# One half-width dt·x product, doubled by transfers, and a by-lane copy of x, in a four-direction selective scan on eight cores

## The chip, the cores and the metric

One Trainium2 chip, 8 cores, one program; each core computes one image of the batch and the cores exchange nothing in the part of the kernel that is spoken of here. The metric is the device time in microseconds of the slowest core. Engine names: PE is TensorE (PEld its weight loads), DVE VectorE, ACT ScalarE, POOL GpSimd, SP SyncE, which issues most of the transfers.

## The reference, cut to what matters

Layer 0 is a two-dimensional selective scan. For each of K = 4 directions k over L = 64·64 = 4096 positions, D_INNER = 192 channels d and 16 states n:

```
xs  = [x0, x1, reversed x0, reversed x1]          # x by rows, x by columns
dt  = softplus(dt_projs(...) + bias)              # [k, d, L]
B,C = x_proj(xs)                                  # [k, 16, L] each
h   = h * exp(dt * A) + (dt * x) * B              # step by step along L
y   = sum_n h * C   +   x * Ds                    # the "D x" term
```

The four y are turned back to rows and added, normalised, gated and projected; a layer of attention and a feed-forward follow. The change is in the scan and in the stage before it.

## The kernel before, in words

Three stages follow each other, each a block with a barrier at its end; SyncE waits for the outstanding stores before the barrier.

**phase1** makes x (convolution and silu), B and C (`rows`) and dt (`dts`) and stores them to DRAM. VectorE runs six of nine convolution taps (L276), ScalarE takes each result twice, by rows (L310) and by columns (L313), takes B and C (L319, L321), and at the end twelve softplus passes (L341). SyncE stores xs by rows (L206), rows (L209 to L214), xs by columns (L211) and two parts of dts (L218); the last six stores of dts go out on ScalarE's queue (L347, L353).

**phase2** is the scan. The work is 16 steps (direction by segment of SEG = 1024 positions; directions in the order 0, 1, 3, 2, the last two backwards) of DB = 3 tiles of DW = 64 channels: TILES = 48, counted X. A tile holds 64 channels twice on the 128 partitions, since a partition is (ni, channel) with NI = 2 of the 16 states. So a tile has eight units (`np`, two states each), in two quads of four, or four pairs of two units. Per tile:

- SyncE loads dt twice into dt2 (`load_dt`, L577) and x twice into x2 (`load_x`, L585), once a step the rows B broadcast (`load_reps`, L597, 16 transfers of 256 KB) and C (`load_ccol`, L609), stores y (`store_y`, L620) and in backward steps loads the forward y again (`load_yprev`, L631). All of these go through SyncE's one queue in the order that the loop over X writes, waits included.
- GpSimd makes dtx = dt·x, 128×1024 (`make_dtx`, L669), and for each pair u = dtx·B, 128×2048 (`make_u`, L680); after each second pair it copies four columns of state (`keep_states`, L688). make_dtx(X + 1) stands between pairs j = 2 and j = 3 of tile X. u has a ring of UP = 3 pairs.
- ScalarE makes exp(dt·A) for each unit into a two-deep PSUM tile dA (`decay`, L753), copies the transposed h to SBUF (`take_transposed`, L759) and takes the finished y (`take_y`, L764).
- VectorE runs one scan of 128×1024 per unit (L728), with dA from PSUM and u from SBUF, and eight builds of the matrix D of C per step (`build_d`, L710), all in the step's first tile.
- TensorE transposes h (L810), multiplies with D and adds into ybank (L823). `start_y` begins a tile's ybank: in the first four steps with D x (L797), in backward steps with yprev (L791).

`start_y` takes x in 32 small matmuls, eight banks by four lanes m, because ybank has on partition 32m + i the position 32i + 4b + m of bank b:

```
for b in range(BANKS):
    for m in range(4):
        last = nc.tensor.matmul(ybank[m * TB:(m + 1) * TB, b * DW:(b + 1) * DW],
                                x2[0:DW, X % DT_RING, 4 * b + m:SEG:TB], keep["d_diag"][:, db, :], ...)
```

**phase3** does the norms, the attention and the feed-forward.

Of the kernel before, what the change touches and what calls it, by code (L numbers as in the profile page):

```python
# [5 lines left out]
FP32 = mybir.dt.float32  # L6
# [74 lines left out]
def phase1(nc, a, xs, rows, dts, keep):  # L81
# [9 lines left out]
    with ctx:  # L91
# [35 lines left out]
        by_cols = keep["arena"][0:HALF, L:3 * L].rearrange("p (t l) -> p t l", t=CT)  # L127
        HL = L // 2
# [18 lines left out]
        proj_out = sem("p1_proj_out")  # L147
        conv_mm = sem("p1_conv_mm")
# [45 lines left out]
        def _(sp):  # L194
# [25 lines left out]
            sp.wait_ge(cols_stored, 16 * CT)  # L220
            sp.wait_ge(stored, 16 * (UNITS + NSEG + 1 + 2))
# [59 lines left out]
        def _(act):  # L281
# [33 lines left out]

            def take_rows(e):
# [43 lines left out]
            for j in range(UNITS):  # L360
# [115 lines left out]
def phase2(nc, xs, rows, dts, ytok, keep):  # L476
# [15 lines left out]
    DT_RING = 3  # L492
    REP_RING = 6
# [23 lines left out]
    with ctx:  # L517
        sb, ps, sem = memory(nc, ctx)
        dt2 = sb("dt2", [128, DT_RING, SEG])
        x2 = sb("x2", [128, DT_RING, SEG])  # L520
# [9 lines left out]
        yprev = sb("yprev", [128, 2, CH])  # L530
        dA = ps("dA", [128, 2, SEG])
# [5 lines left out]
        x_loaded = [sem(f"x_loaded_{n}") for n in range(DT_RING)]  # L537
# [4 lines left out]
        dtx_done = [sem(f"dtx_done_{n}") for n in range(DB)]  # L542
# [17 lines left out]
        def _(sp):  # L560
            def tokens(step):
                return ds(segment(step) * SEG, SEG)

            def load_dt(X):
                step, db = divmod(X, DB)
# [9 lines left out]
                first = direction(step) // 2 * DI + db * DW  # L575
                for ni in range(NI):
                    sp.dma_start(dt2[ni * DW:(ni + 1) * DW, X % DT_RING, :], dts[direction(step) % 2, first:first + DW, tokens(step)]  # L577
                                 ).then_inc(dt_loaded[X % DT_RING], 16)
# [934 lines left out]
```

## Time and profile before

| | us |
|---|---|
| median of 3 runs (1389.25 to 1393.37) | 1392.88 |
| the profiled execution's own time | 1388.92 |
| its span, slowest core | 1387.1 |
| its other cores' spans | 1375.2 to 1384.4 |
| busy: DVE / POOL / PE / ACT | 1118.0 / 1045.0 / 990.1 / 958.6 |

Busy time over the whole span hides the stages: phase1 fills the first 145 us, phase2 reaches from there to about 1197 us, phase3 takes the rest. A share of the span is therefore no answer to what bounds a stage; the rows below are mostly from single stretches. The execution's time is 1.8 us over the span and 4.0 us under the median of the runs.

### The profile page before, as it was taken

What the parts mean: (1) busy time and instruction counts of PE and PEld (TensorE: products, weight loads), DVE (VectorE), ACT (ScalarE), POOL (GpSimd) and SP (SyncE); (2) the same over time, 40 slices, a digit from 0 to 9 for tenths busy, and PEclk for the clock granted to TensorE, in tenths of its full rate; (3) what the DMA queues carried; (4) which work ended last, traced back from release to release, by engine and by line L of the source; (5) the groups of instructions that cost most, each with busy time, mean ns of one, the idle gap of its engine ahead of it and who ended that gap; (6) DMA issues with size and microseconds to landing.
All of it is one profiled execution on the core that took longest, in us unless ns stands there. A gap on an engine that the chain in (4) does not pass through costs nothing. (4 is left out here: it accounts for less than half of the span.)

```text
span 1387.1 us, 39393 instructions; the slowest of 8 cores (1375.2 to 1387.1 us)
## 1 busy us (share of the span) xinstructions
PE 990.1 (71%) x16926; PEld 740.7 (53%) x16926; DVE 1118.0 (81%) x991; ACT 958.6 (69%) x1375; POOL 1045.0 (75%) x372
## 2 busy tenths in 40 slices
PE   5984027786887777687777877787787877565675
PEld 2331026675776666565666656566666656323364
DVE  3870059999999999999999999999899999225677
ACT  2447028797888888797888879788888879331124
POOL 0000059999999999999999999999999999024204
PEclk9998568999999999999999999999998999765766
DMA  3129976656547474756667675767757650570001
GB/s 70 45 61 296 264 172 149 151 117 141 133 108 156 119 166 106 160 121 134 142 122 157 141 159 140 176 130 151 154 116 159 140 126 13 109 149 0 1 1 46
DMA packets 140692, 173.41 MB, mean 125 GB/s; under 512 B 98694, under 2 KB 108646, under 8 KB 139238
## 3 DMA queue, kind: packets, MB, share of 16 engines
q1 hardware_dynamic: 139654, 160.41, 52.0%
q10 hardware_dynamic: 864, 10.49, 2.4%
q8 instruction: 133, 2.18, 0.7%
q14 instruction: 41, 0.34, 0.1%
HBM read 135.71 MB, written 35.13 MB: 123 GB/s over the span
## 5 line engine op out<-in xcount | busy, mean ns | idle before, releaser
L680 POOL TENSOR_TENSOR u<-dtx,reps 128x2048 f32<-128x2048 f32 x192 | 878.2, 4619 | 11.8 <-DMA reps<-rows 11.8
L728 DVE TENSOR_TENSOR_SCAN arena<-dA,state,u 128x1024 f32<-128x1024 f32 x288 | 657.0, 2332 | 34.5 <-POOL u L680 30.2
L810 PE MATMUL pT<-ident,arena 128*128 128x128 f32 x3072 | 480.9, 304 | 150.3 <-ACT hT L759 80.4
L753 ACT ACTIVATE dA<-dt,Aneg 128x1024 f32<-128x1024 f32 x384 | 431.3, 1123 | 180.3 <-DVE arena L728 148.5
L810 PEld LDWEIGHTS pT<-ident,arena 128*128 128x128 f32 x3072 | 404.2, 197 | 216.8 <-ACT hT L759 108.6
L759 ACT ACTIVATE hT<-pT 128x512 f32<-128x512 f32 x768 | 417.2, 594 | 29.1 <-PE pT L810 27.9
L823 PE MATMUL ybank<-hT,arena 128*32 128x64 f32 x12288 | 281.3, 228 | 130.2 <-ACT hT L759 105.1
L823 PEld LDWEIGHTS ybank<-hT,arena 128*32 128x32 f32 x12288 | 202.9, 113 | 199.4 <-ACT hT L759 138.0
L728 DVE TENSOR_TENSOR_SCAN arena<-dA,u 128x1024 f32<-128x1024 f32 x96 | 214.1, 2272 | 62.9 <-POOL u L680 58.8
L669 POOL TENSOR_TENSOR dtx<-dt,x 128x1024 f32<-128x1024 f32 x48 | 116.0, 2417 | 171.9 <-DMA x<-xs 171.9
L710 DVE TENSOR_TENSOR arena<-pmask,ccol 128x512 f32<-128x512 f32 x128 | 80.7, 671 | 0.0
L993 POOL TENSOR_TENSOR p_gate<-p_gate,p_aff 96x1024 f32<-96x1024 f32 x8 | 19.0, 2377 | 57.5 <-ACT p_aff L1119 57.5
L410 PE MATMUL p_pconv<-p_early,p_diag 96*96 96x512 f32 x96 | 45.9, 632 | 4.4 <-ACT arena L313 4.4
L1263 POOL TENSOR_TENSOR p_ob<-p_o,b2q 128x384 f16<-128x384 f16 x8 | 8.0, 1004 | 54.0 <-ACT p_o L1368 53.6
L983 POOL TENSOR_TENSOR arena<-arena 128x768 f32<-128x768 f32 x8 | 14.3, 1802 | 43.4 <-DMA arena<-ytok 43.4
L276 DVE SCALAR_TENSOR_TENSOR p_conv<-p_early,p_taps,p_conv 96x1024 f32<-96x1024 f32 x32 | 41.0, 1281 | 1.1
L1140 PE MATMUL p_pz<-p_xin,w_z 96*96 96x512 f32 x32 | 25.7, 979 | 21.5 <-DMA p_xin<-in_xT 21.5
L1149 PE MATMUL p_pnorm<-ident,p_yn 128*96 128x128 f32 x64 | 15.4, 422 | 33.9 <-DVE p_yn L1027 26.9
L732 DVE COPY pmask<-mask 128x32 f32<-128x32 f32 x1 | 0.2, 195 | 45.8 <-PEq L91 45.8
L410 PEld LDWEIGHTS p_pconv<-p_early,p_diag 96*96 96x96 f32 x96 | 16.3, 172 | 33.2 <-issue 33.2
L791 PE MATMUL ybank<-yprev,ident 128*128 128x512 f32 x48 | 29.5, 700 | 3.9 <-ACT yout L764 3.8
L1149 PEld LDWEIGHTS p_pnorm<-ident,p_yn 128*96 128x96 f32 x64 | 11.6, 196 | 38.4 <-DVE p_yn L1027 32.6
(138 smaller groups left out, 595.8 us busy)
## 6 DMA issues: line engine op xcount, KB each, us to landing
reps<-rows SPq DMA_DIRECT2D x256, 256.0 KB, 8.1
dt<-dts SPq DMA_DIRECT2D x96, 256.0 KB, 4.7
x<-xs SPq DMA_DIRECT2D x96, 256.0 KB, 4.8
ytok<-yout SPq DMA_DIRECT2D x192, 64.0 KB, 3.5
dts<-arena ACTq DMA_DIRECT2D x4, 2048.0 KB, 28.7
yprev<-ytok SPq DMA_DIRECT2D x96, 64.0 KB, 3.6
xs<-p_by_rows SPq DMA_DIRECT2D x8, 384.0 KB, 3.0
xs<-arena SPq DMA_DIRECT2D x2, 1536.0 KB, 12.9
```

Of the source, the lines that this page charges most:

```text
L276: nc.vector.scalar_tensor_tensor(result, window(t, c, tap, SR), taps[:, t, tap:tap + 1], source, ALU.mult, ALU.add).then_inc(tapped, 1)
L410: last = nc.tensor.matmul(pconv[0:HALF, j % 2, half * CH:(half + 1) * CH], diag[:, t, tap, :], window(t, 2 * c + half, tap, CR), start=(ta ...
L669: nc.gpsimd.tensor_tensor(dtx2[:, X % 2, :], dt2[:, X % DT_RING, :], x2[:, X % DT_RING, :], ALU.mult).then_inc(dtx_done[X % DB], 1)
L680: nc.gpsimd.tensor_tensor(u[:, P % UP, :, :], dtx2[:, X % 2, :].unsqueeze(1).broadcast_to([128, 2, SEG]), reps[:, rep_slot(step, j), :, :] ...
L710: nc.vector.tensor_tensor(D[:, g, part * PT:(part + 1) * PT, :, :], pmask[:, 0:TB].unsqueeze(1).unsqueeze(1).broadcast_to([128, PT, NI, TB ...
L728: nc.vector.tensor_tensor_scan(h[:, G % HQ, np, turn], dA[:, U % 2, turn], u[:, U // 2 % UP, U % 2, turn], state[:, col:col + 1] if step % ...
L753: nc.scalar.activation(dA[:, U % 2, :], dt2[:, X % DT_RING, :], ACT.Exp, scale=keep["Aneg"][:, col:col + 1]).then_inc(exp_done, 1)
L759: nc.scalar.activation(hT[:, n % HT_RING, :], pT[:, n % 2, :], ACT.Copy).then_inc(hT_done, 1)
L791: nc.tensor.matmul(ybank[:, :], keep["ident"][:, :], yprev[:, X % 2, :], start=True, stop=True).then_inc(y_started, 1)
L810: last = nc.tensor.transpose(pT[:, n % 2, m * 128:(m + 1) * 128], quad[:, 4 * b + m:NP * SEG:TB], keep["ident"][:, :])
L823: last = nc.tensor.matmul(ybank[m * TB:(m + 1) * TB, b * DW:(b + 1) * DW], D[:, g, b * 4 + m, ni, :], hT[:, n % HT_RING, m * 128 + ni * DW ...
L1149: last = nc.tensor.transpose(pnorm[:, t, j * 128:(j + 1) * 128], yn[:, e % 2, j, t * HALF:(t + 1) * HALF], keep["ident"][:, :])
```

## The change

1. In phase1 a second copy of the rows' x is made, by lanes: `take_lanes(j)` on ScalarE reads the 96×1024 piece of by_rows as (i r) and writes it as (r i), r = 32 lanes, and SyncE stores it to a new DRAM tensor `lanes`, eight pieces in all. It is queued in SyncE's loop between the stores of xs; the take of the softplus pass n = 4, which overwrites by_lanes, waits for those stores, and so does the end of the stage.
2. In phase2 `start_y` of the first four steps reads x_tile, one 64×1024 load from lanes (which shares its memory with yprev), and does one matmul per bank in place of four.
3. dt·x is made once per channel. `load_pack` brings dt and x of a tile in halves, positions 0 to 511 on partitions 0 to 63 and 512 to 1023 on partitions 64 to 127, so `make_dtx` is 128×512. `double_dtx` then copies each half to both halves of the partitions of dtx2 by transfers, SBUF to SBUF. Tiles 0 and 1 (DIRECT = 2) are still made the old way, full width (`make_dtx_first`). dt2 is still loaded twice, for the decays. x2 goes.
4. make_dtx(X + 2) now stands after pair j = 1 of tile X; the first u of a tile waits for the doubled transfers.
5. reps are loaded with 8 transfers of 512 KB per step in place of 16 of 256 KB.
6. SyncE's order per iteration X: double_dtx(X + 1), load_dt(X + 2), store_y(X − 2), load_pack(X + 3), load_yprev(X + 1), ccol and reps, load_x(X + 1) (first four steps alone).

The core of the diff:

```
 phase1, SyncE, in the loop over c and t
+                    sp.wait_ge(laned, c * CT + t + 1)
+                    sp.dma_start(lanes[t * HALF:(t + 1) * HALF, c * SEG:(c + 1) * SEG], by_lanes[t][:, c * SEG:(c + 1) * SEG]).then_inc(lanes_stored, 16)
...
+            sp.wait_ge(lanes_stored, 16 * UNITS)
 phase1, ScalarE
+            def take_lanes(j):
+                c, t = divmod(j, CT)
+                act.wait_ge(silu_rows, j + 1)
+                part = slice(c * SEG, (c + 1) * SEG)
+                nc.scalar.activation(by_lanes[t][:, part].rearrange("p (r i) -> p r i", r=TB),
+                                     by_rows[:, t, part].rearrange("p (i r) -> p r i", r=TB), ACT.Copy).then_inc(laned, 1)
...
+                if n == 4:
+                    act.wait_ge(lanes_stored, 16 * UNITS)
...
                 if j == BEHIND + 4:
                     take_low(0)
+                take_lanes(j)
 phase2, SyncE
             def load_dt(X):
-                if X >= DT_RING:
-                    sp.wait_ge(exp_done, (X - DT_RING + 1) * NG * NP)
-                    sp.wait_ge(dtx_done[(X - DT_RING) % DB], (X - DT_RING) // DB + 1)
+                need(sp, exp_done, (X - DT_RING + 1) * NG * NP)
+                if DT_RING <= X < DT_RING + DIRECT:
+                    sp.wait_ge(dtx_first, X - DT_RING + 1)
...
+            def load_pack(X):
...
+                slot = (X - DIRECT) % PACK_RING
+                old = X - PACK_RING
+                if old >= DIRECT:
+                    sp.wait_ge(dtx_loaded[old % 2], 64 * (old // 2))
+                for half in range(2):
+                    part = slice(half * DW, (half + 1) * DW)
+                    sp.dma_start(dtp[part, slot, :], source(dts, X, half * CH, CH)).then_inc(pack_loaded[slot], 16)
+                    sp.dma_start(xp[part, slot, :], source(xs, X, half * CH, CH)).then_inc(pack_loaded[slot], 16)
+
+            def double_dtx(X):
+                sp.wait_ge(dtx_packed, X - DIRECT + 1)
+                need(sp, u_done, (X - 1) * 4)
+                for half in range(2):
+                    product = xp[half * DW:(half + 1) * DW, (X - DIRECT) % PACK_RING, :]
+                    for ni in range(NI):
+                        sp.dma_start(dtx2[ni * DW:(ni + 1) * DW, X % 2, half * CH:(half + 1) * CH], product).then_inc(dtx_loaded[X % 2], 16)
 
             def load_x(X):
                 step, db = divmod(X, DB)
-                if X >= DT_RING:
-                    sp.wait_ge(y_started, X - DT_RING + 1)
-                for ni in range(NI):
-                    sp.dma_start(x2[ni * DW:(ni + 1) * DW, X % DT_RING, :], xs[direction(step) % 2, db * DW:(db + 1) * DW, tokens(step)]
-                                 ).then_inc(x_loaded[X % DT_RING], 16)
+                if step >= NSEG:
+                    return
+                need(sp, y_started, X)
+                sp.dma_start(x_tile, lanes[db * DW:(db + 1) * DW, ds(segment(step) * SEG, SEG)]).then_inc(x_loaded, 16)
...
             load_dt(0)
-            load_x(0)
+            load_x_first(0)
...
             load_dt(1)
-            load_x(1)
+            load_x_first(1)
+            load_x(0)
+            load_pack(2)
             for X in range(TILES + 2):
                 step, db = divmod(X, DB)
+                if DIRECT <= X + 1 < TILES:
+                    double_dtx(X + 1)
                 if X + 2 < TILES:
                     load_dt(X + 2)
                 if X >= 2:
                     store_y(X - 2)
-                if X + 2 < TILES:
-                    load_x(X + 2)
+                if X + 3 < TILES:
+                    load_pack(X + 3)
...
+                if X + 1 < TILES:
+                    load_x(X + 1)
 phase2, GpSimd
             def make_dtx(X):
-                pool.wait_ge(dt_loaded[X % DT_RING], 32 * (X // DT_RING + 1))
-                pool.wait_ge(x_loaded[X % DT_RING], 32 * (X // DT_RING + 1))
-                need(pool, u_done, (X - 1) * 4)
-                nc.gpsimd.tensor_tensor(dtx2[:, X % 2, :], dt2[:, X % DT_RING, :], x2[:, X % DT_RING, :], ALU.mult
-                                        ).then_inc(dtx_done[X % DB], 1)
+                slot = (X - DIRECT) % PACK_RING
+                pool.wait_ge(pack_loaded[slot], 64 * ((X - DIRECT) // PACK_RING + 1))
+                nc.gpsimd.tensor_tensor(xp[:, slot, :], dtp[:, slot, :], xp[:, slot, :], ALU.mult).then_inc(dtx_packed, 1)
...
-                if j == 0:
-                    pool.wait_ge(dtx_done[db], step + 1)
+                if j == 0 and X < DIRECT:
+                    pool.wait_ge(dtx_first, X + 1)
+                if j == 0 and X >= DIRECT:
+                    pool.wait_ge(dtx_loaded[X % 2], 64 * (X // 2))
...
-                if j == 2 and X + 1 < TILES:
-                    make_dtx(X + 1)
+                if j == 2 and X + 1 < DIRECT:
+                    make_dtx_first(X + 1)
+                if j == 1 and X + 2 < TILES:
+                    make_dtx(X + 2)
 phase2, TensorE, start_y
                 for b in range(BANKS):
-                    for m in range(4):
-                        last = nc.tensor.matmul(ybank[m * TB:(m + 1) * TB, b * DW:(b + 1) * DW],
-                                                x2[0:DW, X % DT_RING, 4 * b + m:SEG:TB], keep["d_diag"][:, db, :],
-                                                start=(b == 0), stop=True, skip_group_check=True)
+                    last = nc.tensor.matmul(ybank[:, b * DW:(b + 1) * DW], x_tile[:, b * 128:(b + 1) * 128],
+                                            keep["d_diag"][:, db, :], start=(b == 0), stop=True, skip_group_check=True)
```

## Rows read from the trace of the kernel before

**Rows 1.** The span in 40 slices, page part 2: GpSimd's busy tenths.
```profile
POOL 0000059999999999999999999999999999024204
```
**Rows 2.** A step, by windows: us; PE, PEld, DVE, ACT, POOL busy; clock, DMA share, GB/s.
```profile
998.00:1060.00 62.00, 48.86 (x956) 38.72 (x952) 58.87 (x33) 51.79 (x75) 62.00 (x22) 0.94 0.68 148
```
**Rows 3.** Waits in 230 to 1180 us: who waited for whom, us, times, longest.
```profile
ACT dA L753 <- DVE arena L728: 114.1, 104, 2.6
...
DVE arena L728 <- POOL u L680: 44.5, 30, 2.4
...
DVE arena L728 <- ACT dA L753: 1.5, 2, 1.3
```
**Rows 4.** GpSimd in order of time, steady part and last tile: start us, us, line.
```profile
242.48 2.44 POOL L669 TENSOR_TENSOR dtx<-dt,x 128x1024 f32<-128x1024 f32 x1
...
1154.13 2.48 POOL L669 TENSOR_TENSOR dtx<-dt,x 128x1024 f32<-128x1024 f32 x1
1156.46 9.20 POOL L680 TENSOR_TENSOR u<-dtx,reps 128x2048 f32<-128x2048 f32 x2
...
1174.88 4.65 POOL L680 TENSOR_TENSOR u<-dtx,reps 128x2048 f32<-128x2048 f32 x1
```
**Rows 5.** Groups of instructions by line: busy us, mean ns.
```profile
L983 POOL TENSOR_TENSOR arena<-arena 128x768 f32<-128x768 f32 x8 | 14.3, 1802 | 43.4 <-DMA arena<-ytok 43.4
...
L1266 POOL TENSOR_TENSOR p_res<-p_ob,p_t 128x384 f32<-128x384 f16 x8 | 8.5, 1064 | 0.6
```
**Rows 6.** VectorE in order of time, a step's last tiles, the next step's builds.
```profile
832.02 18.03 DVE L728 TENSOR_TENSOR_SCAN arena<-dA,state,u 128x1024 f32<-128x1024 f32 x8
850.49 18.50 DVE L728 TENSOR_TENSOR_SCAN arena<-dA,state,u 128x1024 f32<-128x1024 f32 x8 [0.45 <-POOL u L680]
...
878.17 1.26 DVE L710 TENSOR_TENSOR arena<-pmask,ccol 128x512 f32<-128x512 f32 x2
879.35 2.34 DVE L728 TENSOR_TENSOR_SCAN arena<-dA,state,u 128x1024 f32<-128x1024 f32 x1
```
**Rows 7.** GpSimd's start in phase2, in order of time.
```profile
184.61 4.50 POOL L680 TENSOR_TENSOR u<-dtx,reps 128x2048 f32<-128x2048 f32 x1 [4.80 <-DMA reps<-rows]
...
201.12 2.38 POOL L669 TENSOR_TENSOR dtx<-dt,x 128x1024 f32<-128x1024 f32 x1 [4.32 <-DMA x<-xs]
203.45 9.00 POOL L680 TENSOR_TENSOR u<-dtx,reps 128x2048 f32<-128x2048 f32 x2
```
**Rows 8.** SyncE's issues at that start, and the landing of the 194.50 pair.
```profile
194.50 1.24 SPq L585 DMA_DIRECT2D x<-xs  x2
...
DMA to landing us min/median/max: 7.1/8.2/9.3
```
**Rows 9.** ScalarE in order of time: the last silu by columns of phase1.
```profile
100.34 1.10 ACT L313 ACTIVATE arena<-p_pconv,p_cbias 96x1024 f32<-96x1024 f32 x1
```
**Rows 10.** Windows of phase1's end, columns as in Rows 2.
```profile
100.00:105.00 5.00, 4.51 (x7) 1.91 (x8) 0.00 (x0) 4.92 (x7) 0.00 (x0) 0.66 0.27 79
...
110.00:120.00 10.00, 5.70 (x40) 1.56 (x40) 0.00 (x0) 10.00 (x7) 0.00 (x0) 1.00 1.00 303
```
**Rows 11.** SyncE's queue, 690 to 938 us (four backward steps): its waits.
```profile
SPq L577 <- ACT dA L753: 56.1, 11, 10.9
SPq L631 <- DMA ytok<-yout: 11.8, 8, 5.3
```
**Rows 12.** SyncE's issues in a backward step, in order of time.
```profile
851.25 1.12 SPq L577 DMA_DIRECT2D dt<-dts  x2
852.42 2.56 SPq L620 DMA_DIRECT2D ytok<-yout  x4
855.02 1.26 SPq L585 DMA_DIRECT2D x<-xs  x2
856.38 3.33 SPq L631 DMA_DIRECT2D yprev<-ytok  x4
859.75 6.83 SPq L597 DMA_DIRECT2D reps<-rows  x8
```

More of the change, by code:

```diff
@@ L78, in kept_tiles, with phase1 @@
     }
-def phase1(nc, a, xs, rows, dts, keep):
+def phase1(nc, a, xs, lanes, rows, dts, keep):
     PE_TAPS = 3
@@ L127, in phase1 @@
         by_cols = keep["arena"][0:HALF, L:3 * L].rearrange("p (t l) -> p t l", t=CT)
+        by_lanes = [keep["arena"][0:HALF, 3 * L:4 * L], keep["arena"][0:HALF, 0:L]]
         HL = L // 2
@@ L473, in _, with phase2 @@
                 project_dt(n)
-def phase2(nc, xs, rows, dts, ytok, keep):
+def phase2(nc, xs, lanes, rows, dts, ytok, keep):
     STEPS = NK * NSEG
@@ L492, in phase2 @@
     DT_RING = 3
+    PACK_RING = 3
+    DIRECT = 2
     REP_RING = 6
@@ L530, in phase2 @@
         yprev = sb("yprev", [128, 2, CH])
+        x_tile = yprev[0:DW, :, :].rearrange("p a t -> p (a t)")
         dA = ps("dA", [128, 2, SEG])
@@ L536, in phase2 @@
         dt_loaded = [sem(f"dt_loaded_{n}") for n in range(DT_RING)]
-        x_loaded = [sem(f"x_loaded_{n}") for n in range(DT_RING)]
+        x_loaded = sem("x_loaded")
+        x_first_loaded = [sem(f"x_first_loaded_{n}") for n in range(DIRECT)]
+        pack_loaded = [sem(f"pack_loaded_{n}") for n in range(PACK_RING)]
+        dtx_loaded = [sem("dtx_loaded_even"), sem("dtx_loaded_odd")]
         rep_loaded = [sem(f"rep_loaded_{n}") for n in range(REP_RING)]
@@ L541, in phase2 @@
         y_stored = [sem("y_stored_even"), sem("y_stored_odd")]
-        dtx_done = [sem(f"dtx_done_{n}") for n in range(DB)]
+        dtx_first = sem("dtx_first")
+        dtx_packed = sem("dtx_packed")
         u_done = sem("u_done")
@@ L593, in load_reps @@
                     sp.wait_ge(u_done, (old_step * DB + DB - 1) * 4 + old_j + 1)
-                for m in range(2):
-                    for ni in range(NI):
-                        row = (k // 2) * 2 * NSTATE + (2 * j + m) * NI + ni
-                        sp.dma_start(reps[ni * DW:(ni + 1) * DW, rep_slot(step, j), m, :],
-                                     rows[k % 2, row:row + 1, tokens(step)].broadcast_to([DW, SEG])
-                                     ).then_inc(rep_loaded[rep_slot(step, j)], 16)
+                for ni in range(NI):
+                    row = (k // 2) * 2 * NSTATE + 2 * j * NI + ni
+                    sp.dma_start(reps[ni * DW:(ni + 1) * DW, rep_slot(step, j), :, :],
+                                 rows[k % 2, row:row + NI + 1:NI, tokens(step)].unsqueeze(0).broadcast_to([DW, 2, SEG])
+                                 ).then_inc(rep_loaded[rep_slot(step, j)], 16)
             def load_ccol(step):
@@ L605, in load_ccol @@
                 first = (k // 2) * 2 * NSTATE + NSTATE
-                source = rows[k % 2, first:first + NSTATE, tokens(step)].rearrange("(g n m) (i r) -> n i g m r", g=NG, m=NI, r=TB)
+                columns = rows[k % 2, first:first + NSTATE, tokens(step)].rearrange("(g n m) (i r) -> n i g m r", g=NG, m=NI, r=TB)
                 for np in range(NP):
                     for g in range(NG):
-                        sp.dma_start(ccol[np * TB:(np + 1) * TB, step % 2, g, :, :], source[np, :, g]).then_inc(ccol_loaded[step % 2], 16)
+                        sp.dma_start(ccol[np * TB:(np + 1) * TB, step % 2, g, :, :], columns[np, :, g]).then_inc(ccol_loaded[step % 2], 16)
             def y_place(X):
@@ L688, in keep_states @@
                 nc.gpsimd.tensor_copy(state[:, first:first + NP], h[:, G % HQ, :, end]).then_inc(kept, 1)
-            make_dtx(0)
+            make_dtx_first(0)
             for P in range(PAIRS):
@@ L1439, in build @@
         keep = kept_tiles(sb, sem)
-        phase1(nc, a, xs, rows, dts, keep)
-        phase2(nc, xs, rows, dts, ytok, keep)
+        phase1(nc, a, xs, lanes, rows, dts, keep)
+        phase2(nc, xs, lanes, rows, dts, ytok, keep)
         x1 = sb("x1", [C + 1, L])
```

30 lines of the change are left out of this document (21 added, 9 removed).

## The prediction

> **What bounds the kernel now.** I read the 40 slices first, then windows of one step, the waits, and then each engine in order of time. The slices show GpSimd at nine tenths or more in every slice of the scan [rows 1]. The window of one step makes it exact: of 62.00 us GpSimd is busy 62.00, VectorE 58.87, ScalarE 51.79, and the transfers take 0.68 of the 16 engines' time [rows 2]. So GpSimd never waits there, and the waits agree: VectorE waits 44.5 us for GpSimd's u, 1.5 us for ScalarE; ScalarE waits 114.1 us for VectorE [rows 3]. Anything taken off GpSimd shortens the scan until the next engine is full; the window says that this is VectorE, 3.13 us per step behind.
>
> From the first dtx after 230 us (242.48) to the last (1154.13) there are 45 of them, 44 tiles apart: 911.65 / 44 = 20.72 us per tile [rows 4]. Of that dtx takes 2.33 us, from its start to the next u (1154.13 to 1156.46).
>
> **The change, part by part.**
>
> *The half-width product.* No row has a 128×512 product on GpSimd. From below, half of dtx's 2.33 is 1.17 us. From above, the products of 768 and 384 columns last 1.80 and 1.06 us [rows 5]; on the line between them 512 gives 1.06 + 128/384 × 0.74 = 1.31 us. I take the middle, 1.24 us. A tile falls by 2.33 − 1.24 = 1.09, to 19.63 us.
>
> *What VectorE allows.* Eight scans take 850.49 − 0.45 − 832.02 = 18.02 us without a wait, 2.25 each; two builds take 879.35 − 878.17 = 1.18 us [rows 6]. A step needs 24 × 2.25 + 8 × 0.59 = 58.8 us, 19.6 per tile. The two engines end up level: 58.9 us per step on GpSimd, 58.8 on VectorE. Inside a step they are not: VectorE spends 22.7 us on the first tile, with the builds, and 18.0 on the others, so it falls 3.1 us behind and regains it. The ring of u, three pairs, holds some 13 us, so this fits. I charge 2 us for the meeting of two full engines, between 0 and 25; the upper end is the second rival below. That ScalarE and TensorE keep up with scans one after the other is seen in the 18.03 us of eight scans with no wait [rows 6].
>
> *The body.* Before, GpSimd runs from the u at 203.45 to 1174.88 + 4.65 = 1179.53 [rows 4, 7], with 46 dtx in it: 107.2 us. After, this stretch holds 45 half products (tiles 3 to 47): 55.8 us. Minus 51.4 us; at the bounds 1.17 and 1.31, 54.6 and 48.3.
>
> *The start of the scan.* Here the change costs. Before, u of pair 1 ends at 189.1, pair 2 follows, and GpSimd waits until 201.12 for x of tile 1; the u of pair 3 starts at 203.45 [rows 7]. Now make_dtx(2) stands after pair 1, ahead of pair 2 on GpSimd, and waits for load_pack(2), queued behind dt, x of tile 1 and one x_tile load. Its place in SyncE's queue is about that of the x pair issued from 194.50, which takes up to 9.3 us to land, 203.8 [rows 8]; with one more issue ahead I take 204.3. Then 1.24 of product, 4.5 of pair 2, 2.33 of dtx_first(1): pair 3 starts at 212.4. Plus 9.0 us; 6 if the pack lands with x at 201.1, 13 if it lands 4 us later. VectorE, which waits for pair 2, cannot hide this.
>
> *Phase1.* Eight lane copies on ScalarE, one per unit; all but the last stand in ScalarE's waits for VectorE's taps. The last stands after the silu at 100.34 [rows 9], ahead of the remaining rows and the twelve softplus passes that feed the last stores. Silu by columns writes SBUF at a stride in 1.10 us; I charge 1.05. The eight stores move 3 MB more; the transfers are at 0.27 of their time at 100 to 105 us, but full from 110 on [rows 10], so only the last piece, 0.39 MB at 303 GB/s = 1.3 us, may be paid. Sum 2.0 us, between 0 and 3.7. On SyncE the lane stores are queued ahead of the stores of rows and columns; that is the same microsecond, not another.
>
> No row shows ScalarE reading SBUF at a stride. The Trainium skill ("SBUF — State Buffer", Door 1: The DMA port swizzle) says that each access that crosses to a new 16-byte line pays a penalty, and the lane copy reads every 32nd float. By it, at an estimated double duration, phase1 would grow by another microsecond, and the sum by as much.
>
> *D x in one matmul per bank.* Twelve tiles lose three matmuls of four. TensorE waits for ScalarE, not the other way round, so I cost and credit nothing. The new load_x waits on SyncE for the previous tile's start_y; double_dtx and load_dt stand behind it, and they have most of a tile.
>
> *SyncE's queue.* The wait for u of the last tile (double_dtx) now stands first; behind it are load_dt, the y stores, load_pack, yprev, ccol and reps. double_dtx(X + 1) goes out when tile X − 1's u are done and is needed one tile, 19.6 us, later; four issues (2.6 us at the y stores' rate) and a landing of up to 9.3 leave 7 us. In a backward step SyncE waits (56.1 + 11.8)/4 = 17 us of 62.1, so it issues for 45 [rows 11]. The change takes off x, 3 × 1.26, and half of the reps issues, two groups of eight a step at 6.83, if an issue of double size costs the same, and adds 24 issues at 2.56 per four, 15.4 [rows 12]: 50 to 57 us of 58.9. It fits, narrowly.
>
> *Sum.* −51.4 + 9.0 + 2.0 + 2 = −38.4 us. Against the profiled execution's 1388.92 that is 1350.5; it stood 4.0 us under the median of the runs, from which it would be 1354.5. I say **1352**.
>
> **The rivals.**
>
> *SyncE's queue becomes the bound (slower).* If the fuller queue makes issues dearer, at the yprev price (3.33 per four) for y stores, packs and doubled transfers too, a backward step costs 45 − 3.8 + 20.0 + 2.3 = 63.5 us with unchanged reps, and SyncE, not GpSimd, sets the step: GpSimd then waits at each tile's first u for dtx_loaded. It decides from 58.9 us on and loses against before from 62.1. At 4.0 per four for doubled transfers, packs, y stores and yprev alike, a step is 45 − 3.8 + 24.0 + 6.3 = 71.5 us: eight backward steps lose 8 × 9.4 = 75, eight forward ones still win 8 × 3.3 = 26, plus 13: about 1450; at 66 us, 1407. Against it: SyncE waits 17 us per step today.
>
> *VectorE's chain binds with small waits (faster, less).* VectorE has had 3 us of idle time per step; with none, each hiccup of ScalarE or TensorE counts. At 0.5 us a tile, 48 tiles: 24 us, 1374.
>
> *The doubled transfers land late (no change).* If they hold GpSimd for 0.83 us at the first u of each of 46 tiles, the 38.4 us are given back: 1389 to 1393. The landings leave 7 us, so this needs a much fuller queue.
>
> That the product isn't shortened can't be: GpSimd's durations fall with the columns [rows 5].
>
> **How the numbers follow.** Forecast 0.70 (its own range 1340 to 1364, the bounds of its terms, VectorE's apart); VectorE's chain 0.13; SyncE's queue 0.11; late transfers 0.06. About 0.3% (4 us) is what a measurement of this kernel can tell from no change. The case of late transfers lies half within that, half above: same 0.03, slower 0.11 + 0.03 = 0.14, faster 0.83. Range: the forecast with some margin below and VectorE's case with its own spread above, 1337 to 1382; this leaves out the last two cases, 0.17.
>
> **What would show it.** Right: dtx of 128×512 at 1.2 to 1.3 us, a tile at 19.6 to 19.8; VectorE's wait for u under 20 us in the scan; GpSimd's third u at 206 to 208; a first pair 3 near 214. Wrong: GpSimd idle before the first u of tiles, released by dtx's transfers (SyncE or landing late); SyncE with no waits in a backward step; VectorE waiting for dA; a lane copy of 2 us and more.

## The result, and the profile after

The changed kernel takes 1386.74 us (median of 20 runs, 1376.21 to 1396.08), the kernel before on the same chip 1392.16 (20 runs): ratio 0.9962, 95% interval 0.9947 to 0.9977, or 5.4 us faster. The forecast was 38.4 us. The profiled execution took 1382.66 us, its span 1380.9. For the runs below, medians count every execution, while the ratios leave out the one in ten of F2, of H1 and of H4 that was in a slower state.

The slices of the page, GpSimd and the transfers (against [rows 1]):

```profile
POOL 0000029999998899999989999999999999124204
...
DMA  3239996878787878778768889778887761570001
```

GpSimd's row has eights inside the scan, where it had none. By windows (columns as in [rows 2]): the scan without its ends, one stretch of 62 us that is not full, one that is:

```profile
240.00:1130.00 890.00, 702.89 (x14234) 576.01 (x14222) 852.76 (x467) 756.38 (x1094) 860.25 (x309) 0.95 0.79 172
...
310.00:372.00 62.00, 47.83 (x922) 40.22 (x920) 55.56 (x31) 47.63 (x71) 55.29 (x20) 0.89 0.79 164
...
510.00:572.00 62.00, 46.87 (x1038) 38.71 (x1036) 62.00 (x34) 55.32 (x81) 62.00 (x24) 1.00 0.78 172
```

From 510 to 572 both engines are busy all the time, as the prediction had it. From 310 to 372 both stand, VectorE for 6.4 us, GpSimd for 6.7. The window 240 to 1130 of the kernel before has GpSimd at 890.00 of 890 and the transfers at 0.65; the granted clock of TensorE is 0.95 in both, so it is not what differs:

```profile
240.00:1130.00 890.00, 691.95 (x14410) 564.58 (x14408) 840.97 (x458) 746.15 (x1073) 890.00 (x302) 0.95 0.65 141
```

Who waits for whom, 230 to 1180 us (against [rows 3]; the first block is the changed kernel, the second the kernel before):

```profile
ACT dA L816 <- DVE arena L791: 64.3, 70, 1.4
...
ACT hT L822 <- PE pT L871: 57.1, 55, 5.7
...
PE ybank L884 <- issue: 45.9, 22, 5.1
POOL u L741 <- DVE arena L791: 22.3, 15, 5.0
DVE arena L791 <- ACT dA L816: 22.0, 11, 4.2
...
POOL u L741 <- DMA reps<-rows: 4.1, 1, 4.1
...
POOL u L741 <- DMA dtx<-xp: 3.2, 1, 3.2
```

```profile
ACT hT L759 <- PE pT L810: 22.8, 48, 1.1
PE ybank L823 <- issue: 20.2, 11, 3.4
```

VectorE's 44.5 us of waits for u are gone; it now waits 22.0 us for ScalarE's dA, GpSimd waits 22.3 us for VectorE to free a u, ScalarE 57.1 us for transposes (22.8 before), and TensorE stands 45.9 us for "issue", for nothing that the profile can name (20.2 before, core by core 3.5 to 31.1; now 23.7 to 50.8). Only 7.3 us of GpSimd's waits are for transfers directly.

GpSimd's start and its last product (against [rows 4, 7]), in order of time:

```profile
188.72 4.49 POOL L741 TENSOR_TENSOR u<-dtx,reps 128x2048 f32<-128x2048 f32 x1 [6.17 <-DMA reps<-rows]
208.82 1.26 POOL L729 TENSOR_TENSOR xp<-dtp,xp 128x512 f32<-128x512 f32 x1 [15.61 <-DMA xp<-xs]
210.05 4.52 POOL L741 TENSOR_TENSOR u<-dtx,reps 128x2048 f32<-128x2048 f32 x1
214.53 2.33 POOL L724 TENSOR_TENSOR dtx<-dt,dtx 128x1024 f32<-128x1024 f32 x1
216.83 9.03 POOL L741 TENSOR_TENSOR u<-dtx,reps 128x2048 f32<-128x2048 f32 x2
...
1166.69 4.60 POOL L741 TENSOR_TENSOR u<-dtx,reps 128x2048 f32<-128x2048 f32 x1
```

The half product takes 210.05 − 208.82 = 1.23 us to the next start. The account of the two profiled executions closes with that. Pair 3 starts at 216.83 and not at 203.45: +13.4. The stretch from there to the end of the last u has 45 half products for 46 whole ones, −51.4. GpSimd stands in it for 22.3 + 4.1 + 3.2 = 29.6 us, where it stood for none. Sum −8.4; measured, the last u ends at 1171.29 and not at 1179.53, −8.2. What follows it takes 209.6 and not 207.6 us, +2.0: −6.2, and the spans differ by 6.2. So the saving is there in full, and over four fifths of it go to a late start and to waits that did not exist.

The metric is the slowest of eight cores, and the cores now differ more. In the mean of the eight cores of these two executions the span falls by 12.5 us, from 1381.6 to 1369.2: GpSimd's work from pair 3 to the last u −51.2, the start +12.6, idle time +22.9, what follows +3.2. Among the eight cores of the changed kernel idle time goes from 13.1 to 29.7 us and the span from 1357.5 to 1380.9, and the two rise together (correlation 0.88). Over its 20 runs the slowest core lies on average 15.0 us above the mean core; in the runs of the kernel before whose cores are on record (four chips) it is 6.4 to 7.7. So some 8 us of what was lost, by estimate, is the spread of the cores.

The lane copies, by line (ns: least, median, most):

```profile
L327 ACT ACTIVATE arena<-p_by_rows x8: 1957/2023/2062, 44.3 to 102.4; 96x1024 f32<-96x1024 f32 x8
```

They take 2.02 us, where 1.05 was charged and "2 us and more" was named as a sign against.

**One stall, followed through.** TensorE's weight loads, ScalarE, VectorE and GpSimd in order of time (start us, us, then idle time before it and its releaser):

```profile
356.70 0.74 PEld L871 LDWEIGHTS pT<-ident,arena 128*128 128x128 f32 x6
360.73 0.39 PEld L871 LDWEIGHTS pT<-ident,arena 128*128 128x128 f32 x2 [3.28 <-issue]
...
361.56 0.60 ACT L822 ACTIVATE hT<-pT 128x512 f32<-128x512 f32 x1 [3.51 <-PE pT L871]
362.05 1.12 ACT L816 ACTIVATE dA<-dt,Aneg 128x1024 f32<-128x1024 f32 x1
...
363.27 9.07 DVE L791 TENSOR_TENSOR_SCAN arena<-dA,state,u 128x1024 f32<-128x1024 f32 x4 [2.47 <-ACT dA L816]
...
361.08 4.57 POOL L741 TENSOR_TENSOR u<-dtx,reps 128x2048 f32<-128x2048 f32 x1
368.01 4.54 POOL L741 TENSOR_TENSOR u<-dtx,reps 128x2048 f32<-128x2048 f32 x1 [2.35 <-DVE arena L791]
```

TensorE stops inside a group of eight weight loads of one line, with no semaphore between the sixth and the seventh. ScalarE runs its program in order, so the next exponential stands behind the copy of the late transpose; VectorE has no dA; GpSimd has filled its three pairs and waits for one to come free. The stop costs more than its length: the granted clock is 1.00 from 350 to 357, 0.50 from 358 to 364 (1.2 of 2.4 GHz) and 0.98 from 364 to 371, and the six weight loads from 360.73 take 1.25 us where the six before the stop took 0.74. What TensorE stops for is in the transfers of 356 to 361 us:

```profile
q1 hardware_dynamic: 304, 0.90, 97.2%
q8 instruction: 1, 0.02, 1.4%
```

One packet of the queue "instruction" of 16 KB; by the trace's records it starts at 357.99 and takes 1.13 us, and TensorE goes on 1.6 us after it has landed. Over the run the queue has

```profile
q8 instruction: 129, 2.11, 0.7%
```

129 packets for 16350 matmuls and as many weight loads of TensorE, a block of 256 instructions each (2 × 16350 / 256 = 128; the kernel before, with 2 × 16926, has 133, and G1 below, with 2 × 10302, has 81). Most of the long stops lie whole multiples of 127 to 128 weight loads apart; with their matmuls these are a block of instructions. The packet goes over the 16 engines that the data took for 97.2% of these 5 us; when the block is asked for, the profile does not show.

This is counted over all eight cores of each run: stops of the weight loads over 0.9 us, between 230 and 1130 us, that end 1.2 to 1.75 us after a packet of this queue has landed; beside them GpSimd's idle time between 240 and 1130 and the span (all three means of a core, from the one profiled execution), and the run's median less that of the kernel before on the same chip. The profiled execution is not always near the median: F1's and I1's is the slowest of four, F3's, G1's and I4's the fastest.

```
                                      late blocks   GpSimd idle   mean span   time against before
before                                    25.1 us          0 us      1381.6             0
E1    before, half the product            29.4 us        5.3 us      1337.4         -40.2
E2    before, more transfers              30.5 us        1.3 us      1385.4          +1.2
E5    E1 and more transfers               42.1 us       13.2 us      1347.6         -35.5
I3    before, loads of B spread           29.4 us        1.0 us      1384.5          -0.8
after                                     47.6 us       22.8 us      1369.2          -5.4
E3    after, rows B not loaded             4.5 us          0 us      1345.5         -40.9
F1    after, earlier start                58.9 us       37.1 us      1376.6         -10.2
F3    after, loads of B spread            37.7 us       14.4 us      1363.4         -17.8
H2    F1 and F3                           33.3 us       10.8 us      1347.8         -29.1
G1    after, half of the y sums            5.9 us       13.6 us      1358.0         -22.8
I2    H2, half of the y sums               7.1 us        9.5 us      1346.3         -37.2
F2    after without the lanes             68.6 us       38.7 us      1386.1         +12.2
H4    F2, block ends moved by half        45.6 us       25.4 us      1370.4          -2.8
H1    after, block ends moved by half     50.3 us       21.2 us      1366.3         -13.1
I1    H2, block ends moved by half        47.9 us       15.3 us      1354.9         -22.7
I4    H2, moved by a quarter              39.7 us       12.8 us      1352.6         -22.1
```

The kernel before has 25 us of late blocks and loses nothing by them: its GpSimd is the bound and works on. That was the cover.

### The profile page after: what moved, and what is told of

Same layout as the page of the kernel before. It is cut to its first block and busy times, and to the rows that moved or that the text cites. A ratio compares the mean times of both kernels' runs of the same rounds, so it can differ in the third digit from the quotient of the medians.

```text
span 1380.9 us, 38376 instructions; the slowest of 8 cores (1357.5 to 1380.9 us)
## 1 busy us (share of the span) xinstructions
PE 991.9 (72%) x16350; PEld 744.7 (54%) x16350; DVE 1112.3 (81%) x991; ACT 969.6 (70%) x1383; POOL 994.6 (72%) x372
## 5 line engine op out<-in xcount | busy, mean ns | idle before, releaser
L741 POOL TENSOR_TENSOR u<-dtx,reps 128x2048 f32<-128x2048 f32 x192 | 878.7, 4590 | 40.0 <-DVE arena L791 22.3
L724 POOL TENSOR_TENSOR dtx<-dt,dtx 128x1024 f32<-128x1024 f32 x2 | 4.7, 2337 | 170.2 <-DMA dtx<-xs 170.2
L729 POOL TENSOR_TENSOR xp<-dtp,xp 128x512 f32<-128x512 f32 x46 | 59.8, 1301 | 15.6 <-DMA xp<-xs 15.6
L427 PE MATMUL p_pconv<-p_early,p_diag 96*96 96x512 f32 x96 | 45.9, 633 | 4.4 <-ACT arena L320 4.4
L827 ACT ACTIVATE yout<-ybank 128x512 f32<-128x512 f32 x48 | 28.1, 584 | 8.1 <-PE ybank L884 8.1
```

Of the source, the lines that this page charges most:

```text
L427: last = nc.tensor.matmul(pconv[0:HALF, j % 2, half * CH:(half + 1) * CH], diag[:, t, tap, :], window(t, 2 * c + half, tap, CR), start=(ta ...
L729: nc.gpsimd.tensor_tensor(xp[:, slot, :], dtp[:, slot, :], xp[:, slot, :], ALU.mult).then_inc(dtx_packed, 1)
L741: nc.gpsimd.tensor_tensor(u[:, P % UP, :, :], dtx2[:, X % 2, :].unsqueeze(1).broadcast_to([128, 2, SEG]), reps[:, rep_slot(step, j), :, :] ...
L827: nc.scalar.activation(yout[:, X % 2, :], ybank[:, :], ACT.Copy).then_inc(y_out, 1)
```

## The experiments

Each time is set against the kernel before on the same chip, since the chips differ by some us (1391 to 1396); "after" stands at −5.4.

**E1: half the product, and no other part of the change.**

```
# the kernel before, make_dtx
+ size = SEG if X < 2 else SEG // 2
+ tensor_tensor(dtx2[:, X % 2, 0:size], dt2[..., 0:size], x2[..., 0:size], ALU.mult)
```

> The kernel before, with dt x made on columns 0 to 511 alone from tile 2 on (the other half of dtx keeps old values, so half of the products are left out); transfers, their order and every other instruction as before. GpSimd loses 46 x 1.1 = 51 us of work and nothing is added, so GpSimd's own sum gives 1338. Theory (TensorE's instruction blocks come late because the transfer engines are fuller in the changed kernel, and nothing covers the wait any more): the transfers are no fuller than before, so TensorE's waits for instructions stay at the 4 to 31 us of before and part of them is paid: 1343 to 1360. Rival 1 (the cover is what counts, not the transfers: with GpSimd and VectorE level, the waits that were always there cost all 30 us): 1365 to 1378. Rival 2 (what is lost is a wait of GpSimd for the doubled transfers or for SyncE's queue): none of these here, 1336 to 1342.

1353.14 us, ratio 0.9717 (0.9675 to 0.976), −40.2, as its theory said. In the mean of the profiled cores GpSimd has 49.2 us less work and stands 4.6 us. So VectorE and the small waits take little of the saving as long as the traffic is that of before; the prediction's main term was right.

**E2 and E5: more transfers, under the kernel before and under E1.**

```
+ for half in range(2):
+     for ni in range(NI):
+         sp.dma_start(extra_to[ni half], extra_from[half]).then_inc(extra_moved[X % 2], 16)   # 4 of 128 KB a tile
```

> The kernel before, with four more transfers of 128 KB, SBUF to SBUF, per tile from tile 8 on, at the place of the doubled ones; nothing waits for their data. Theory: the transfers' share goes from 0.60 to 0.68 up to 0.72 to 0.80, TensorE's waits for instructions (idle that the profile calls issue, before the multiplications with D) go from 4 to 31 us up to 20 to 45 us, and GpSimd's surplus of 1 us per tile still hides most: 1389 to 1400. Rival 1: waits and time as before, 1389 to 1394. Rival 2: as before too, unless SyncE's issues hold loads back.

> The half product of the first run and the four additional transfers per tile of the second one together, on the kernel before; half of the products are left out, and nothing waits for the additional transfers. Theory: as the changed kernel without its later start, 20 to 35 us over the first run: 1365 to 1385. Rival 1: as the first run, within 5 us. Rival 2: as the first run, within 5 us, since no instruction waits for the additional transfers.

E2: 1394.53, 1.0011 (0.9994 to 1.0028); the cover holds. E5: 1357.85, 0.974 (0.9687 to 0.9794), 4.7 us over E1 and under the expected 1365 to 1385: a miss, and its rivals' case (within 5 us of E1; the intervals overlap). The share of the transfer engines rose from 0.63 to 0.75 and the late blocks from 29 to 42 us, but that gave little. A higher mean load alone is not the loss. What of the rest of the change makes the idle time of after (22.8 against 13.2 us) was not run part by part: the rows B in pieces of 512 KB, GpSimd's dependence on the doubled transfers, the place of the block ends.

**E3: the changed kernel without its largest load.**

```
# after, load_reps
+ if step >= 2: return        # and make_u waits for rows B in the first two steps only
```

> The changed kernel with the rows B loaded in the first two steps only (later steps use what lies in the ring, so their B is left out); GpSimd's, VectorE's, ScalarE's and TensorE's work is unchanged, the transfers lose 4 MB per step, about 0.3 of the engines' time. Theory: the waits for instructions fall to under 15 us and the scan runs at GpSimd's 19.7 us per tile: 1345 to 1357. Rival 1: as the changed kernel, 1378 to 1390. Rival 2: between, as the doubled transfers land sooner: 1365 to 1380.

1352.51, 0.9718 (0.9692 to 0.9743), −40.9, as its theory said. The window 240 to 1130:

```profile
240.00:1130.00 890.00, 717.85 (x14720) 587.24 (x14718) 882.30 (x483) 784.38 (x1133) 890.00 (x318) 0.97 0.49 107
```

GpSimd is full, VectorE at 882.30: the two engines do meet at no cost, and TensorE, ScalarE and SyncE do keep up. The loss in the scan without its ends is one of traffic, whoever feels it first. The late start stays: pair 3 starts at 217.16.

**F1 and F3: the start, and the bursts.** In F1 the first half product moves behind pair 3; in F3 a step's eight loads of rows B go out in other portions.

```
# F1, GpSimd                                        # F3, SyncE
- if j == 1 and X + 2 < TILES:                        if db == 0: load_reps(step + 1, 0)
+ if j == (3 if X == 0 else 1) and X + 2 < TILES:   -            load_reps(step + 1, 1)
      make_dtx(X + 2)                               + if db == 1: load_reps(step + 1, 1)
```

> The changed kernel (1386.7 us) with one step of GpSimd moved: the first half product, of tile 2, stands behind pair 3 and not behind pair 1, so that its wait for tile 2's halves (15.61 us at the start of the scan) stands behind two more pairs of products. Theory: the start is a cost of its own, paid in full at the end; pair 3 of tile 0 begins near 204 us and not at 216.83, and the time falls by 9 to 13 us, to 1373 to 1379. Rival: the waits of the body take up what the start gives back, since the transfers are the limit; the time falls by at most 4 us, to 1382 to 1387.

> The changed kernel with the replicated rows B of the next step asked for at tiles 0, 1, 2, 2 of a step and not at tiles 0, 0, 2, 2: the same bytes, in smaller bursts. Theory: the stalls come where a burst stands on the transfer engines ahead of the small transfers and of TensorE's blocks; spreading takes off some of the 30 us that GpSimd stands idle in the scan: 3 to 10 us faster, 1377 to 1384. Rival: only the mean load counts, not the burst: within 2 us of 1386.7.

F1: 1385.68, 0.9919 (0.9896 to 0.9942), 4.8 us better than after, the rival's case. Pair 3 starts 8.8 us earlier (208.03), but no half product is done by then, where after has done one:

```profile
205.73 2.34 POOL L724 TENSOR_TENSOR dtx<-dt,dtx 128x1024 f32<-128x1024 f32 x1 [7.49 <-DMA dtx<-xs]
208.03 4.51 POOL L741 TENSOR_TENSOR u<-dtx,reps 128x2048 f32<-128x2048 f32 x1
```

and GpSimd's idle time rises from 22.8 to 37.1 us, in an execution that is the slowest of the four: the earlier start is partly lost in late blocks again. F3: 1378.05, 0.9876 (0.9832 to 0.9921), 12.4 us better than after, over the expected 3 to 10. The mean load is unchanged:

```profile
240.00:1130.00 890.00, 708.49 (x14349) 579.68 (x14351) 861.20 (x472) 763.76 (x1103) 869.16 (x310) 0.96 0.79 172
```

0.79 of the transfer engines' time, as in after. So at the same mean load the burst counts: with 1, 1 and 2 MB at a step's three tiles, and not 2 MB at the first and 2 MB at the last, late blocks fall from 47.6 to 37.7 us and idle time from 22.8 to 14.4. Most of the late blocks stay.

**G1: 10302 of TensorE's 16350 matmuls, all of the transfers.**

```
# after, add_bank
- for ni in range(NI):
+ for ni in range(NI if not starts(step) and g == 0 and b == 0 else 1):
```

> The changed kernel with half of the matmuls that add a bank to y left out (one state of two, but for the bank that starts a forward tile): TensorE has some 10,400 instructions and not 16,350, so about 81 instruction blocks and not 128, and more idle time to make a late block up; the output lacks half of the sums. All transfers for data stay. Theory: GpSimd's 30 us of idle time in the scan come through TensorE, which stands 3 to 5 us at the end of a block whose successor has not come, then ScalarE's copies, its next exponential, VectorE's scan, and the free buffer of GpSimd: with these gone, 1355 to 1370. Rival: data transfers that land late, or ScalarE by itself, hold the scan: no change, 1380 to 1388.

1373.12, 0.983 (0.9787 to 0.9873), 17.4 us better than after; expected were 17 to 32 (in absolute times it lies 3 us over the range), so the theory holds at its weak end. Its waits in 230 to 1180 us:

```profile
PE ybank L884 <- issue: 3.0, 3, 1.9
...
POOL u L741 <- DMA dtx<-xp: 7.3, 3, 2.8
...
POOL u L741 <- DMA reps<-rows: 6.1, 2, 3.5
...
POOL u L741 <- DVE arena L791: 1.3, 2, 0.8
```

The stops of TensorE are gone (45.9 to 3.0), and with them GpSimd's wait for VectorE (22.3 to 1.3). What is left are direct waits for transfers, 13.4 us, nearly twice those of after. The granted clock of TensorE is 0.88 in the window 240 to 1130, lower than the 0.95 of after, and the kernel is faster all the same. G1 also does less work on TensorE, so that alone it would not tell the block from the work; H4 does.

**F2, H1, H4: the place of the block ends.** F2 takes the store by lanes out: no lane copies, no eight stores, four strided matmuls for a bank's D x again. H1 and H4 put 32 small matmuls where TensorE is idle, ahead of the scan; these are 128 instructions, half a block.

```
# F2: x_tile loaded from xs; ybank[m], x_tile[:, 4*b+m:SEG:TB] for m in range(4); take_lanes and its stores out
# H1 (after) and H4 (F2), TensorE, ahead of the first transpose
+ for _ in range(32):
+     nc.tensor.matmul(pT[:, 0, 0:4], ident, ident[:, 0:4], start=True, stop=True)
```

> The changed kernel without the store by lanes: no lane copies of ScalarE and no eight stores in the first stage, and the D x of a bank is again four matmuls with a stride, on a tile loaded from the plain x. Theory: the copies took 2.02 us each where 1.05 was forecast, but beside other work; the scan's first transfer goes out 2 to 3 us sooner, the four matmuls for one cost nothing, and the time falls by 1 to 4 us, to 1383 to 1386. Rival 1: the first stage is not shortened, and the 576 more TensorE instructions cost what they bring in instruction blocks: same to 3 us slower, 1387 to 1390. Rival 2: the lane copies hold up more than the first issue shows: over 5 us faster, under 1382.

> The changed kernel with 32 small matmuls on TensorE ahead of the scan's first transpose, where TensorE stands idle: 128 instructions, which move the ends of TensorE's blocks of 256 instructions by half a block through the whole scan and change nothing else. Theory: what a late block costs depends on where its end falls against the bursts of rows B and against the work; the kernel without the lanes, whose forward tiles carry 1152 TensorE instructions (4.5 blocks) more, lost some 15 us by that; so the time moves by more than 5 us, likelier up (1392 to 1402) than down. Rival 1: only the load of the transfer engines counts, not the place of the block ends: 1384 to 1390. Rival 2: the 15 us of the kernel without lanes come from its strided matmuls or its transfer of x: 1384 to 1390 here too, and the fourth kernel of this batch stays as slow as the one without lanes.

> The changed kernel without the store by lanes (four strided matmuls for a bank's D x, 1408 where the kernel before took 1396), with the same 32 small matmuls ahead of the scan: from the second direction on, the block ends fall where they fall in the changed kernel (4.5 and 0.5 blocks more). Theory: the place of the block ends made it slow; from the fifth step on GpSimd stands idle as little as in the changed kernel, and the time falls by 5 us and more, to 1388 to 1402. Rival: the strided matmuls or the transfer of x made it slow: 1404 to 1412.

F2: 1408.12, 1.0074 (1.0043 to 1.0105), 17.6 us worse than after, which none of the three cases had. H4, the same with 32 matmuls more: 1388.57, 0.9975 (0.9955 to 0.9996), 15.0 us better than F2. Work that is only added makes the kernel 15 us faster. F2 ahead of H4, TensorE's and GpSimd's waits in 230 to 1180 us:

```profile
PE ybank L880 <- issue: 51.5, 16, 7.3
POOL u L735 <- DVE arena L785: 38.9, 23, 4.6
...
PE pT L867 <- issue: 23.2, 7, 7.1
```

```profile
PE ybank L880 <- issue: 43.7, 25, 5.7
POOL u L735 <- DVE arena L785: 24.9, 17, 4.3
...
PE pT L867 <- issue: 2.4, 1, 2.4
```

In F2 TensorE stops seven times ahead of a transpose, up to 7.1 us long, in H4 once, 2.4 us. H1: 1378.29, 0.9909 (0.9881 to 0.9936), 7.7 us better than after: the time moves by more than 5 us, as expected, but down, where up was held likelier. H1's late blocks, idle time and mean span are those of after within 3 us in the profiled executions, but H1's took 1384.9 us, 6.6 over its median. So the profiles do not show why its median is lower; that stays open. Between H4 and after (0.9975 and 0.9962, overlapping intervals) lie the lanes: at this place of the block ends parts one and two of the change are worth nothing that can be measured.

**H2, H3, and I1, I2, I4: both edits together, and what is left.** H3 adds a third buffer of dA, in SBUF, and lets ScalarE run two exponentials ahead.

```
# H3, on H2
+ dA_slot(U) = dA_third if U % 3 == 2 else dA[:, U % 3, :]
- need(act, scan_done, U - 1)        decay(U + 1)
+ need(act, scan_done, U - 2)        decay(U + 2)
```

> The changed kernel with both edits that made it faster by themselves: the first half product behind pair 3, and the rows B of the next step asked for at tiles 0, 1, 2, 2. Theory: the start (6 us) and the bursts (12 us) are costs at different places, so they add up: 1366 to 1373. Rival: the earlier start meets more late blocks again: 1374 to 1382.

> The kernel before it in this batch (start and spread), with a third buffer of dA (in SBUF, the other two stay in PSUM), and ScalarE two exponentials ahead and not one. Theory: a stall of TensorE reaches VectorE and GpSimd through ScalarE's order, in which the next exponential stands behind the copies of the late transposes; with one exponential more in hand, a stall of up to some 2 us more is hidden: 4 to 12 us faster than that kernel, 1356 to 1369. Rival 1: what is late there comes by transfers or by TensorE's own work, which a further exponential does not help: within 3 us of it. Rival 2: VectorE reads the third buffer from SBUF, beside GpSimd, slower than from PSUM: slower by 5 us and more, seen in the scan's mean duration.

H2: 1362.27 (1358.71 to 1364.76), 0.9788 (0.9754 to 0.9823), −29.1: better than the expected 1366 to 1373, and the version to use. With the bursts gone, the earlier start is worth 11 us (F3 to H2) and not 5. H3: 1618.51, 1.1628. The groups by line of H3:

```profile
L746 POOL TENSOR_TENSOR u<-dtx,reps 128x2048 f32<-128x2048 f32 x192 | 970.9, 5065 | 50.2 <-DVE arena L796 37.2
...
L796 DVE TENSOR_TENSOR_SCAN arena<-dA,state,u 128x1024 f32<-128x1024 f32 x192 | 439.1, 2320 | 1.5 <-ACT dA L821 1.5
L796 DVE TENSOR_TENSOR_SCAN arena<-dA_third,state,u 128x1024 f32<-128x1024 f32 x96 | 426.6, 4444 | 14.9 <-POOL state L754 12.1
...
L754 POOL COPY state<-arena 128x4 f32<-128x4 f32 x94 | 108.0, 1149 | 0.0
```

The scan with both inputs in SBUF takes 4.44 us where the one with dA in PSUM takes 2.32 (the shortest of them 2.32 too, the longest 6.73), and GpSimd's copies of four columns take 1149 ns where others took some 190: the second rival, with 256 us where "5 us and more" stood. So H3 says nothing on the further exponential. The Trainium skill ("GPSIMD Engine Reference", 1. Specifications) says that GpSimd shares its SBUF interfaces with VectorE and contends with instructions that read two SBUF inputs; the rows agree.

> The kernel with the earlier start and the spread loads, with half of the matmuls that add a bank to y left out (the output lacks half of the sums): 81 instruction blocks and not 128. Theory: late blocks of TensorE are most of what is left of GpSimd's idle time, so it falls by 5 to 10 us, to 1351 to 1358. Rival: what is left is transfers that land late, and a lower clock of TensorE: 1359 to 1368.

> The kernel with the earlier start and the spread loads (1362.3) and 32 small matmuls ahead of the scan, which move TensorE's block ends by half a block. Theory: the place of the block ends still matters, since 36 us of TensorE's waits for instructions are left: the time moves by 4 us or more, to under 1359 or over 1366. Rival: what is left of them is hidden by the buffers once the bursts are smaller: 1360 to 1365.

> The kernel with the earlier start and the spread loads, with 16 small matmuls ahead of the scan: block ends a quarter of a block on. Theory: as for the half block, the place matters: the two and the kernel without them lie apart by 4 us and more in at least one pair. Rival: all within 1360 to 1365.

I2: 1358.11, 0.9745 (0.9707 to 0.9783), −37.2, 8.1 us better than H2, at the edge of what its theory said, but the two intervals overlap and the theory's ground is not there: late blocks fall from 33.3 to 7.1 us, GpSimd's idle time only from 10.8 to 9.5, not by 5 to 10, and the mean span by 1.5. In H2, then, late blocks are not shown to be most of what is left. I1: 1372.63, 0.9842 (0.9797 to 0.9887); I4: 1373.22, 0.9838 (0.9809 to 0.9867). Both are some 7 us slower than H2, on another chip and with intervals that just touch H2's. Against the kernel before on the same chip the mean core gains nearly as much (over four runs each 31.8 and 32.1 us, H2's 33.4); what differs is how far the slowest core lies above it, 17.4 and 17.1 us against 10.7. That H2's place of the block ends is a lucky one is not shown beyond doubt.

**I3: the spread alone on the kernel before.** The edit is F3's.

> The kernel before with its rows B of the next step asked for at tiles 0, 1, 2, 2 and not at 0, 0, 2, 2. Theory: GpSimd's own work bounds it all through the scan (890 of 890 us busy), and VectorE's waits have room under it, so smaller bursts are worth nothing there: ratio 0.998 to 1.002. Rival: the bursts cost the kernel before as well, so the 12 us that the spread gave the changed kernel are no price of the change: 1380 to 1388.

1394.58, 0.9994 (0.9974 to 1.0013), as its theory said. The bursts are free as long as GpSimd's own work is longer; the late blocks do not fall here (25.1 and 29.4 us).

## Why the prediction was wrong

*The half product* (−51.4): right; 1.23 us against 1.24, and E1 shows the saving in the run time.

*"I charge 2 us for the meeting of two full engines, between 0 and 25"*: this step failed. Measured are 29.6 us of GpSimd's idle time, and the sign that the prediction named, VectorE waiting for dA, is there with 22.0 us. It was argued from eight scans without a wait [rows 6] that TensorE and ScalarE keep up, but in those rows GpSimd was the slowest, by 3.1 us a step [rows 2], and TensorE's stops, 20.2 us in the same trace, had room under it. The second rival named the mechanism, "each hiccup of ScalarE or TensorE counts", and priced it at 24 us in all with 0.13. It missed that the change itself makes the hiccups longer: it adds transfers (0.65 to 0.79 of the engines' time), and asks for rows B in larger ones, and TensorE's instruction blocks go over the same engines. 20.2 us of stops became 45.9. That the traffic is the cause is shown by E3; which part of it, only for the bursts of rows B (F3, 12.4 us). The prediction asked of the transfers only whether SyncE could issue them and whether they land in time, and both went well enough.

*The start* (+9.0, and 2.0 for phase1): measured +13.4. The wait is the one that was named, GpSimd's for the pack behind pair 1; the pack came at 208.82 and not at 204.3, 4.5 us later and inside the bound of 13 (phase1's own parts, 1.05 and at most 1.3, add to 2.4; its bound of 3.7 does not come out of them); SyncE's first issue of phase2 stood 2.7 us later (147.79 against 145.09). By F1 and H2 it is worth 5 us in the changed kernel and 11 without the bursts.

*The lane copy*: 2.02 us against 1.05. The Trainium skill ("SBUF — State Buffer", Door 1: The DMA port swizzle) says that each access that crosses to a new 16-byte line pays a penalty. The row agrees: this Copy reads SBUF at a stride of 32 floats and took nearly double the silu by columns [rows 9], which reads PSUM; no run separates the stride from the rest. The copies cost nothing that can be measured, since F2 with the block ends moved (H4) is no faster than after.

*D x in one matmul*: costed at nothing, and worth nothing by H4. *SyncE's queue*: it does not bind; GpSimd waits 3.2 us for doubled transfers, and SyncE still waits 32 us between 690 and 938, some 8 us a step. *The late transfers* as a rival: no, 7.3 us in all.

The range failed because its upper end took VectorE's case (1374) with the start as charged. The start 2.4 us dearer and the waits 29.6 and not 24 give the 1382 of the profiled execution, the very edge, and the median lies 5 us above it. The prediction also carried one core's sum to the slowest of eight, at no charge for their spread, which grew by some 8 us.

## What to carry to other kernels

When the bounding engine is relieved, what it covered comes due: list the other engines' stops in the profile before, "issue" too, and count them against the room that the step keeps after the change. Transfers that replace work of an engine are not free when they land in time: they share the engines with TensorE's instruction blocks, so spread large loads over a step, and try a different place of the block ends before judging an edit that changes TensorE's instruction count. Read all cores: waits that differ from core to core raise the slowest core more than the mean. A wait placed ahead of the first products is paid at the start of the stage; put the first one behind the work that is already at hand.

## What the runs showed of the hardware

TensorE's program comes in blocks of 256 instructions over the same 16 engines as the data. With rows B not loaded (share 0.49) the stops that end with a block sum to 4.5 us a core, with all loads (0.79) to 47.6, and one in F2 is 9 us long. In G1, at 0.83 but with 81 blocks for 129, they sum to 5.9. The Trainium skill ("Runtime: NRT & Kernel Launch", Instruction fetch mechanics) says that an engine's instructions are refilled in blocks of 16 KiB, 256 instructions, and that the cost of crossing a block's end is "mostly hidden". The 129 packets of 16 KB agree with the first; the stops of after do not agree with the second, while those of E3 and G1 do.

An edit that only moves TensorE's block ends by 128 instructions changed the time by 15 us (F2 to H4) and by 8 (after to H1). A scan of VectorE whose inputs are both in SBUF took 4.44 us in the mean beside GpSimd (2.32 to 6.73), 2.32 with one of them in PSUM.
